# Values projected behind queries and keys, turned rows kept in the place of later values, low parts subtracted on GpSimd, and a new planned order

**Profile.** One profiled execution on the slowest core, in us unless ns is written; L12 is line 12 of the kernel. 1 busy time (PEld: TensorE's weight loads), 2 busy tenths in 40 slices (PEclk: granted clock), 3 DMA queues, 4 the chain that ended last, 5 costly groups with the idle time before them and its releaser, 6 DMA issues. The chain is left out here.

```text
span 421.9 us, 6947 instructions; the slowest of 8 cores (413.7 to 421.9 us)
## 1 busy us (share of the span) xinstructions
PE 344.2 (82%) x2744; PEld 207.9 (49%) x2744; DVE 236.7 (56%) x329; ACT 208.2 (49%) x276; POOL 69.8 (17%) x129
## 2 busy tenths in 40 slices
PE   0387795699798539999999898999989999649994
PEld 0343353564454318544365444655444654438883
DVE  2303992695978658578878787785880000271014
ACT  1263545018523201456756766667678999223401
POOL 0461402400200026500023000230002101140000
PEclk9999699699999955579999998999998999968999
DMA  6587589713550674022211221222202900300001
GB/s 191 143 111 200 159 177 194 220 57 109 164 158 14 188 167 66 2 75 75 65 46 54 76 63 51 56 69 76 76 3 67 344 2 2 102 11 2 0 2 50
DMA packets 24011, 38.87 MB, mean 92 GB/s; under 512 B 3974, under 2 KB 12998, under 8 KB 23978
## 3 DMA queue, kind: packets, MB, share of 16 engines
q1 hardware_dynamic: 21338, 35.80, 31.9%
q10 hardware_dynamic: 2640, 2.62, 2.1%
HBM read 27.66 MB, written 9.96 MB: 89 GB/s over the span
## 5 line engine op out<-in xcount | busy, mean ns | idle before, releaser
L829 ACT ACTIVATE prob<-banks 128x1024 f32<-128x1024 f32 (+1 forms) x136 | 129.2, 1009 | 53.8 <-PE banks L714 36.8
L929 DVE TENSOR_REDUCE mx<-banks 128x2 f32<-128x1024 f32 (+1 forms) x112 | 129.7, 1199 | 33.8 <-PE banks L668 27.1
L734 PE MATMUL banks<-prob,v_all 128*17 128x256 f32 (+1 forms) x1088 | 80.4, 401 | 0.6 <-ACT raw L849 0.6
L668 PE MATMUL banks<-k_all,q_all 48*128 48x512 f32 (+3 forms) x192 | 43.7, 469 | 13.5 <-DMA k_all<-keys_scratch 6.9
L714 PE MATMUL banks<-q_all,k_all 52*128 52x256 f32 (+1 forms) x320 | 39.1, 329 | 1.5 <-DVE mx L929 0.8
L668 PE MATMUL banks<-k_all,q_flex 48*128 48x512 f32 (+1 forms) x128 | 27.8, 451 | 14.6 <-DMA k_all<-keys_scratch 9.3
L734 PEld LDWEIGHTS banks<-prob,v_all 128*17 128x17 f32 x1088 | 23.3, 99 | 29.3 <-issue 14.3
L1044 POOL TENSOR_TENSOR acc<-acc,raw 128x256 f32 x16 | 11.7, 730 | 150.5 <-ACT raw L849 150.5
L668 PEld LDWEIGHTS banks<-k_all,q_all 48*128 48x128 f32 x192 | 20.7, 216 | 32.1 <-issue 11.0
L714 PEld LDWEIGHTS banks<-q_all,k_all 52*128 52x128 f32 x320 | 26.6, 201 | 18.9 <-DVE mx L929 6.9
L632 PE MATMUL banks<-w_v,hT 128*128 128x256 f32 x128 | 32.6, 399 | 0.7 <-ACT v_all L815 0.7
(11 more groups left out here) (107 smaller groups left out, 369.9 us busy)
## 6 DMA issues: line engine op xcount, KB each, us to landing
k_all<-keys_scratch SPq DMA_DIRECT2D x64, 128.0 KB, 2.5
keys_scratch<-high SPq DMA_DIRECT2D x8, 512.0 KB, 4.0
keys_scratch<-low SPq DMA_DIRECT2D x8, 512.0 KB, 4.2
k_all<-keys_scratch SPq DMA_DIRECT2D x64, 64.0 KB, 2.5
w_f<-in_w SPq DMA_DIRECT2D x4, 1024.0 KB, 10.8
xs<-in_x ACTq DMA_DIRECT2D x5, 512.0 KB, 12.6
xs<-in_x SPq DMA_DIRECT2D x4, 512.0 KB, 6.0
w_late<-in_wmod SPq DMA_DIRECT2D x1, 1024.0 KB, 18.3
```

Of the source, the lines that this page charges most:

```text
L668: mm = nc.tensor.matmul(to[:, r, columns], q_of[rows, q_at:q_at + P], k_all[rows, k % KRING, b, keys], start=True, stop=True)
L734: mm = nc.tensor.matmul(sums()[32 * j:32 * j + VW, q0:BLOCK], v_all[:, kc * TILES + tile, g, j, :], prob[:, s % PROBS, r, b, q0:BLOCK], st ...
L829: nc.scalar.activation(prob[:, s % PROBS, :, :, q0:BLOCK], heads_of(("score", s))[:, :, :, q0:BLOCK], ACT.Exp, scale=float(HD) ** -0.5).th ...
L929: done = nc.vector.tensor_reduce(mx[:, g % 2, slot, t, :, b:b + 1].rearrange("p r o -> p (r o)"), of[:, :, 0:seen], AX_X, ALU.max)
```

**Timings so far.**

| | us |
|---|---|
| median of 3 runs | 424.48 (423.42 to 424.6) |
| profiled execution, its own time | 423.74 |
| span of its slowest core (core 3) | 421.9 |
| spans of the other cores | 413.7 to 420.1 |
| TensorE busy, core 3 | 344.2 (82%) |
| VectorE busy | 236.7 (56%) |
| ScalarE busy | 208.2 (49%) |
| GpSimd busy | 69.8 (17%) |

**Computes.**

```python
h = _layernorm(x) * (1 + ca) + sa
q, k, v = (shape_heads(h @ W.T) for W in (Wq, Wk, Wv))        # 16 heads of 16
q = q * cos + _rotate_every_two(q) * sin
k = k * cos + _rotate_every_two(k) * sin
attn = softmax(q @ k.T * hd ** -0.5 + causal_mask)
x = x + ga * ((attn @ v) @ Wo.T)
h = _layernorm(x) * (1 + cb) + sb
xn = _layernorm(h) * ln_scale + ln_bias
x_attn = xn @ attn_w.T + attn_b + h
out = gelu((gelu(x_attn @ w1[e] + b1[e]) @ w2[e] + b2[e]) @ next_w.T + next_b)
x = x + gb * out
```

**Modification.**

- `v` comes behind the projections of all queries and keys in urgency (`STAGE`), no longer between them. For this `hT` has eight places in place of three. Each lies where the values of the next chunk will be written, so `take_v` of a chunk also waits for the projection of that chunk's keys, and `turn` and `modulate` wait for nothing of the kind any more. The ones beside the values (`ones`, a memset on GpSimd) are written after all `v`.
- `cut` moves from VectorE to GpSimd, word for word otherwise.
- `XRING` is 4: SP issues chunk 3 of x at the start, ScalarE the four later ones.
- At the start of GpSimd the four register loads of `place`, the rounding of `sel` and the masks stand behind later items; `cs_f` is cleared at once. SP's DMA of the first angles waits for that clearing, and all that stands behind it on SP with it.
- The planner's durations, urgencies and limits are new, `extra()` adds the cost of the masked items, and so every engine's order is another one.

```diff
-XRING, HRING = 3, 3
+XRING = 4
@@ the planner
-UNIT_STAGE, MOST_STAGE = 5.7, 4.9
-UNIT_MOST, SCORE_MOST, UNIT_BIAS = 608, 300, 0.47
+UNIT_STAGE, MOST_STAGE = 58, 12.261
+UNIT_MOST, SCORE_MOST, UNIT_BIAS = 1779, 1892, 0.568
-STAGE = {"normalise": (10, 2), "modulate": (10, 4), "take_qk": (10, -4), "high": (10, -2), "take_v": (5, 49.8),
+STAGE = {"normalise": (10, 68.7), "modulate": (10, 5.9), "take_qk": (10, 15.3), "high": (10, -67.3), "take_v": (5, 68.5),
...
-    line("DVE", DVE_NS, "cut", ITEMS, lambda i: some(("high", i), ("store", PARTS * (i - 2) + 1 if i >= 2 else -1)))
+    line("POOL", POOL_NS, "cut", ITEMS, lambda i: some(("high", i), ("store", PARTS * (i - 2) + 1 if i >= 2 else -1)))
@@ attention
-    hT = put("hT", STAGE_AT + 64, [P, HRING, HALF, CW])
+    hT = [put(f"hT{c}", V_AT + 4.25 * (c + 1), [P, HALF, CW]) for c in range(CHUNKS)]
             load_x(2)
+            load_x(3)
             sp.dma_start(w_v[:, :, :], a["wvT"].rearrange("(h p) n -> p h n", p=P)).then_inc(wv_in, 16)
@@ scalar
             def modulate(c):
-                if c >= HRING:
-                    act.wait_ge(qk_ps, c - HRING + 2)
-                    act.wait_ge(v_ps, V_CHUNK * (c - HRING + 1))
             def take_values(n):
                 act.wait_ge(v_ps, n + 1)
+                act.wait_ge(qk_ps, n // V_CHUNK + 1)
@@ gpsimd
+            def cut(i):
+                after(pool, stored[1][i % 2], STORES * (i // 2))
+                pool.wait_ge(high_done, i + 1)
+                nc.gpsimd.tensor_tensor(low[:, i % 2, :, :], rot[:, i % 2, :, :], high[:, i % 2, :, :].bitcast(F32), ALU.subtract)\
+                    .then_inc(low_done, 1)
...
             nc.gpsimd.memset(ones[:, :], 1.0).then_inc(set_done, 1)
-            pool.wait_ge(places_in, 16)
-            place = [pool.value_load(place_s[0:1, f:f + 1], min_val=0, max_val=BLOCK) for f in range(FLEX)]
+            nc.gpsimd.memset(cs_f[:, :], 0.0).then_inc(cs_zero, 1)
             pool.wait_ge(set_done, 2)
-            nc.gpsimd.memset(cs_f[:, :], 0.0).then_inc(cs_zero, 1)
-            pool.wait_ge(sel_in, 16)
-            nc.gpsimd.tensor_copy(sel_r[:, :], sel_f[:, :]).then_inc(sel_cut, 1)
...
+                elif kind == "ones":
+                    pool.wait_ge(v_ps, VS)
+                    nc.gpsimd.memset(v_all[:, :, :, :, HD:VW].rearrange("p o g j d -> p (o g j) d"), 1.0).then_inc(vone_set, 1)
```

99 lines of the change are left out of this document (54 added, 45 removed).

**Estimate beforehand.** TensorE bounds attention; the first stage holds 52 us of TensorE gaps to shorten. First score 131 + 251.6 = 382.6 us of span, + 1.8 outside = 384.4, 0.7 for the median: 385 us; range 372 to 404, 378 to 391 at 0.55.

**Outcome.** Faster: a run takes 7.2% less time than it did.

| | before | after |
|---|---|---|
| median (range) | 424.54 us (423.42 to 424.64) | 394.48 us (392.57 to 407.15) |
| ratio | 1 | 0.928, 95% interval 0.923 to 0.933 |
| profiled execution | 423.74 us | 395.62 us |
| span of its slowest core | 421.9 us (core 3) | 393.8 us (core 5) |
| spans of the other cores | 413.7 to 420.1 us | 387.0 to 393.3 us |

The change takes off 30 us, 7%, where 39.5 us were forecast.

What follows compares the result with a forecast made beforehand.

Steps and rivals of the forecast that it cites:

- The three stretches: Start to first unit 64 us, first unit to first score 67, first score to end of span 251.6.
- GpSimd's start: Start of first stage: register loads and `sel` rounding leave the first `rstd`'s path; first normalisation at 11.6, 6.7 us earlier.
- x of chunk 3: First stage: issued from SP, it lands near 18 us, not 34.9; item 0's products begin near 30, 14 us earlier.
- I put its landing at 34: First stage: second angles' DMA lands at 34 us, rounded at 35; TensorE stands still about 3 us.
- 84%: First unit to first quad's last unit: TensorE's busy share, taken from 80 to 145 before, making 51 us of work 61.
- the one us of turn-taking: Behind the first unit: GpSimd's subtractions hold up VectorE's `rotate`; 1 us taken, bounds 0 and 13.
- Rival (a): VectorE and GpSimd take turns throughout; first score at 143, time 397 us; chance 0.16.
- rival (b): Stores pace the first stage; first score at 148, time 402 us, or 413 with 8.6 us landings; chance 0.13.
- (c): The floor: TensorE finds work at every point, first score at 120, time 374 us; chance 0.10.
- (d): Attention: late keys from loads 9 to 11 onward give the gain back, slower than before, 440 us with eight waits; chance 0.03.
- (e): First stage does not shorten because something hidden ahead of item 0 replaces the wait for x; 424 us; chance 0.03.
- the two terms of 1.5 us: Attention: values groups split oftener, +1.5 us; loads 9 to 11 behind the maxima's spread delay next quad's units, +1.5.

Runs made afterwards that it cites:

- both moves: Changed kernel with late and output weights' DMAs issued ahead of load 4 and chunk 4's angles ahead of the queries' loads: 390.49 us, the one undisturbed execution.

**Why the prediction was right or wrong.**

The time fell inside the range and 9.5 us above the forecast. The three stretches miss by +13.3, -6.2 and +4.1 us, which is the 11.2 us by which the span is longer than the sum. That it came as near as this is in part luck: a stretch forecast too short and one forecast too long cancelled by half.

**GpSimd's start: right in place, without effect.** First normalisation at 11.64 (forecast 11.6). That this is worth little behind the angles, the prediction did not see: the experiments give it about one us.

**x of chunk 3: right in place, without effect.** Moments at 17.92 (forecast: before 22), item 0 at 30.64 (forecast: 30). Chunks 4 and 5 were used at 21.3 and 22.9, not at 28 and 30: chunk 4 was asked for at 13.75 and used 7.6 us later, not 14.5. So item 0 was not held by x at all, as its line shows, but by the banks of the angles, and that it began at 30 is luck. Its 14 us did not carry over, as the run with x late shows.

**The step that failed: "I put its landing at 34".** The second angles were rounded at 40.68, with TensorE waiting 7.20 and not 3 us. I had named what stands ahead of them, 1 MB of late weights and the output weights, and then priced the queue with the DMA share of before, 0.68 of 62 us. The change pulls the same bytes forward: the share is now 0.81 of 77.3 us, 62.6 us of work. A second wait of the same kind, 5.91 us behind the queries' load, was not in the sum at all. The start of that stretch 5.9 us late (41.4 for 35.5), the second wait 5.9, and TensorE's own work 30.0 us for 28.2: 13.6, the miss of 13.3. The weights ahead are shown as the cause of some 4 of the first 5.9 by the run with the weights late. TensorE's own work is longer for a reason that the sum had not either, the clock behind each wait:

```profile
41.40:48.00 6.60, 6.57 (x19) 5.11 (x20) 0.71 (x6) 1.70 (x3) 5.18 (x7) 0.50 0.11 37
```

A pair of values tiles took 3.78 us there and 1.99 later, a turn 1.91 and 1.04, the keys behind the second wait 5.29 and 3.60. The prediction had named this as a sign of being wrong: from 41.4 to 77.3 four chunks took 9.0 us each, paced by the DMAs of angles, and not 7.2.

**The filling: 84% was too little.** I had taken it from 80 to 145 of before, but that stretch had waits of another kind, for VectorE's maxima and for keys, and the 84% stood for them. Now it is 93%, and the 61 us to the end of the first quad's units came out as 50 (77.3 to 127.5). Behind them pass 2.8 us until VectorE has taken the last maxima, which the sum did not have, and the chain from there to the first score took 7.8 us (130.34 to 138.12) for 6. The prediction's own terms give 64 + 60.7 + 6 = 130.7 without the one us of turn-taking, and its sum counts that us within the 131. The account of TensorE (51 us, measured 56.6 with the 3.7 of the late rows, which stood on TensorE between two waits for maxima) and of VectorE (53 us, measured 55.06) was about right, VectorE's by luck in part: three items stood there and not four, and some 5 us of the next quad's maxima, which it had left out. The part in common, VectorE's 55.1 us of work, stayed when the first unit came 9.5 us earlier on core 5 with both moves: its first score came 3.8 us earlier.

**The low part on GpSimd: right in size, and the turn-taking stood elsewhere.** 2.6 us forecast for a subtraction, 2.44 in the mean of nine. `rotate` pairs were held up three times:

```profile
50.59 2.81 DVE L916 TENSOR_TENSOR rot<-rot,rest 128x512 f32<-128x512 f32 x2
55.92 1.29 DVE L916 TENSOR_TENSOR rot<-rot,rest 128x512 f32<-128x512 f32 x2
62.03 2.04 DVE L916 TENSOR_TENSOR rot<-rot,rest 128x512 f32<-128x512 f32 x2
74.61 1.83 DVE L916 TENSOR_TENSOR rot<-rot,rest 128x512 f32<-128x512 f32 x2
```

Against the 1.29 us of a free pair that is 1.5 + 0.8 + 0.5 = 2.8 us, all ahead of the first unit where TensorE waited for angles; the three items behind it (not five, as I had counted) show none, so the one us meant for them was not needed. Twice a subtraction was running when the pair began (49.48 to 51.84, 60.55 to 62.91), the third time the copies of the queries (73.16 to 75.90). The subtraction at 75.86 took 2.81 for 2.35. That is what the Trainium skill says of the two engines (SBUF — State Buffer, "Who interferes with whom"), and the trace agrees on the turn-taking: each pair stood about as long as was left of the instruction that ran on GpSimd, and a full 2.35 us in none of the three cases. Rival (a) fell: three pairs of nine, and the first score is late for the angles.

A wait that the prediction had no term for is that of VectorE's item 2, 6.10 us at 48.20. In GpSimd's order the first subtraction (45.65) stands behind the second and third roundings, though its `high` was done at 36.2. It seems to have cost little: SP's stores of item 0 stood behind the third angles anyway (46.66), and with the subtraction on VectorE the queries' load went out at 52.40 (core 4) where it had at 52.49.

**The stores: rival (b) fell.** Between first unit and first score of core 5 no idle time of TensorE is released by the keys' DMA; the landing of the low part's store is 4.5 us in the median and 12.5 at most. The only such wait is 0.54 us at 140.21. Rivals (c) and (d) fell as well: the first score comes at 138 and not at 120, and attention took no longer than on the slowest core before (196.3 for 198.1 us). Of (e) one part came true, by another cause: the stretch up to the first unit did not shorten, but for angles behind item 0 and not for something ahead of it.

**Attention: right on seven cores, short on the slowest.** The prediction took core 2's 251.6 us from first score to end and named 250 to 253. Seven cores of the changed kernel took 250.9 to 252.9; core 5 took 255.7. Of its 4.1 us more, 1.3 are the last stage (59.4 for 58.1), and 2.8 attention. There core 5 had the low clock a second time; core 3, with the full clock, is the second line:

```profile
260.00:290.00 30.00, 27.99 (x278) 13.61 (x280) 20.57 (x21) 20.14 (x24) 0.73 (x1) 0.89 0.18 52
...
260.00:290.00 30.00, 28.31 (x312) 13.79 (x316) 20.71 (x21) 23.18 (x27) 2.23 (x6) 1.00 0.18 51
```

The low clock behind the first score did not go with the wait for keys: the gaps of the maxima's last chain are enough to bring it. Without it attention takes 186.6 us. So it costs some 7 us in the mean of the cores (193.5), and core 5's two stretches of it 9.7 (196.3). No wait of `take_v` appeared in attention and none for keys but the 0.54 us above, so neither of the two terms of 1.5 us shows.

**What to carry to other kernels.**

When an engine has work of two kinds, one that others wait for and one that nobody waits for yet, do the first kind first and keep the second beside the part that another engine paces: undone one by one, the other parts that were tried cost three us at most each, and with this one undone nothing was left of the 30, though a poor order had its share in that. When a change pulls a stage forward, price each small DMA on whose landing it hangs in the new, denser traffic, not in that of the old trace, and look for every DMA of that kind. Where two inputs of a later step are late together, a gain on one is not a gain: item 0 came 10 us earlier or later and the first unit stood still. When you undo a part and plan anew, look at what the new order holds up before you call the loss the price of the part.

**What the hardware showed that I had not expected.**

- TensorE stood still for 1.9 of the 8 us ahead of 138 on core 5, 1.49 us at most at a time, and 17.9 us at a granted clock of 0.50 (1.2 GHz) followed, though it was busy 17.3 of them. With the idle time filled by transposes that nobody reads the clock stayed at 1.00. The same fall came in the kernel with the values moved back, when TensorE stood 0.34 us out of each 1.13.
- The second angles, two small transfers issued from 26.6 us on behind 1 MB of late weights (17.2 us from issue to landing) and the output weights, were rounded at 40.7. With those weights moved behind them TensorE still waited 1.8 to 6.3 us for them, by the core, where it had waited 7.1 to 10.5. What else stands in their way was not taken apart.
- GpSimd's subtraction of 128x1024 takes 2.35 us where VectorE's takes 1.22, and up to 2.81 beside VectorE's own on SBUF tensors.
